# Attention with a mixture of experts on one core: scores of the smaller blocks up to nine steps ahead of their products

## The chip, the core and the metric

The kernel runs on one core of one Trainium2 chip. Its time is the device time of one execution in microseconds (us); the kernel before took 785.13 us, the median of three runs (784.42 to 788.86). Five queues run side by side and meet only at semaphores: TensorE (PE, with its weight loads shown apart as PEld), VectorE (DVE), ScalarE (ACT), GpSimd (POOL) and SyncE (SP), which only issues DMAs here. Within a queue the order is the program's.

## What is computed

One transformer layer on 4096 tokens of 256 numbers, in fp32: a causal attention with one head, and then a mixture of 8 experts of which each token takes its best 2.

```python
x = x + attn(layernorm(x))        # softmax over all earlier tokens, scale 1/16
x = x + moe(layernorm(x))         # top 2 of 8 experts, 256 -> 512 -> 256, with biases b1, b2
...
scores = jnp.einsum('bqd,bkd->bqk', Q, K) * scale
scores = jnp.where(causal, scores, -jnp.inf)
attn = jax.nn.softmax(scores, axis=-1)
...
h = jax.nn.relu(jnp.einsum('ebsd,edh->ebsh', xm, W1) + b1[:, None, None, :])
y = jnp.einsum('ebsh,ehd->ebsd', h, W2) + b2[:, None, None, :]
```

## The kernel before

**Units.** Queries are taken in 16 blocks of 256. The k-th block worked on is block b = `ORDER[k]`: 0, 1, 2, 15, and then 14 down to 3. Block b meets the keys in b + 1 units of 256 keys, 136 units in all, in the order `UNITS`. One unit is one tile of scores and one product with the values. Every matmul is done as three (high times high, high times low, low times high), so scores of a unit are 12 matmuls on PE (line 537) and its product 12 more (lines 640, 642 and 644).

**What a unit goes through.** PE makes its scores in one of two PSUM buffers; ACT copies them to a slot of a ring in SBUF (`save_scores`, L854); DVE takes them into the running maximum of the block (`running_max`, L1053; for a block's first unit a mask and a maximum, L1041 and L1048; after a block's last one the two halves, L1061). When all units of the block are in, PE transposes the maximum (`transpose_max`, L615), DVE reduces it to one number per query (`max_of_queries`, L1065), PE spreads that over the partitions (`spread_max`, L621) and ACT copies it (`save_max`, L860). Only then the block's units can be finished: DVE subtracts the maximum (`shift`, L1079; two instructions for a first unit, L1074 and L1075), ACT takes the exponential (`exps`, L864) and its high part (`p_high`, L870), DVE the low part (`p_low`, L1008 into `ring_lo`), and PE multiplies with the values (`weigh_values`). The ring has 21 slots (`SLOTS`), so a unit's scores wait in a slot until its product is done.

**The order.** It is written out ahead of time in steps 0 to 155. `PV_STEP` gives the step of each unit's product, `SC_STEP` that of its scores, `MAX_STEP` that of a block's transposed maximum, and all queues run the same loop over steps. From step 26 on there is a product in every step; scores are missing in one step between two blocks and in the last steps. In step s DVE makes, in this order, the output of a finished block (`attention_out`, L1089 to L1098; step `OUT_STEP`, the step of the next block's first product) and its statistics, one step later the choice of experts (`choose`, L1121 on), two more steps later the slots of the routed rows (`slots`, L1143 on, step `R_STEP`); then `max_of_queries`, `p_low` of the unit whose product is in step s + 1, `shift` of the one in step s + 3, `running_max` of the scores of step s, and low parts of expert weights (`w1_low`, `w2_low`, L1008 into `w_lo`). The product of a block's first unit writes the PSUM from which `attention_out` reads, so it waits for the `logit` of the block before (L1098). After the 13th block DVE also makes a first table of the experts' rows (`first_table`, L1163 to L1179, in step 144).

**Other steps that hang on the same numbers.** Expert weights are loaded by SP where the keys and values of finished blocks lay: W1 of a place once the last scores with its keys are made (`W_LAST`, `W1_FREE` from `SC_STEP`, `W1_STEP`), split three steps later (`W1_WAIT`); W2 from `PV_STEP`. W1 of the two parked experts comes back by POOL (L1521, `fetch_w1`). The biases b1 and b2 (L477, L480) go where the ring lay and are loaded in the step in which the last unit of those slots has had its product (`B1_AFTER`, `B2_AFTER`, worked out from `ring_slots`). In step 148 SP loads W2 of the last expert and the rows of the first 8 tiles of the experts' stage (L454); in step 150 it loads the residual of the last block (L408). The experts' stage begins when the last block's `attention_out` is done and both biases have landed; it runs over 71 tiles of 128 routed rows.

## Time and profile before

| what | us |
|---|---|
| median of three runs | 785.13 (784.42 to 788.86) |
| the profiled execution, its own time | 790.41 |
| span from its first to its last instruction | 788.4 |
| start and blocks with gaps in the order (steps 0 to 25) | 0 to about 137 |
| attention with a product in every step (26 to 155) | about 137 to 522 |
| experts' stage | about 522 to 788 |

Busy shares of the span: PE 93%, PEld 88%, DVE 71%, ACT 53%, POOL 38%. These are averages over stages with different limits, so the table by stretches in the section of rows says more. A row of a timeline gives start, duration, engine, line, operation and tiles; square brackets give the idle time of that queue just before and what ended it. Consecutive instructions overlap a little, so what an instruction costs its queue is the distance to the next start. Idle times of PE are read at its weight loads (PEld), which go ahead of each matmul. The profiled execution is some 5 us longer than the median run; differences between before and after are worked out within it and then set off against the median.

### The profile page before, as it was taken

The numbers are of one execution on the slowest core, as the hardware profiler recorded it, in microseconds if no ns is written. First come the engines' busy times: TensorE is split into PE (matmuls) and PEld (weight loads), VectorE is DVE, ScalarE is ACT, GpSimd is POOL, SyncE is SP. The second block draws the span as 40 slices with busy tenths as digits, with TensorE's granted clock in tenths as the row PEclk, the third lists the DMA queues.
The fourth block names the chain that finished last, engine by engine and source line by source line (L and its number), as shares of the span: only waits on it lengthen the run. The fifth ranks groups of instructions, "written<-read, shape, count | busy, mean of one in ns | idle before, by whom it ended". The sixth has DMA issues, their size and how long they took to land.

```text
span 788.4 us, 18209 instructions
## 1 busy us (share of the span) xinstructions
PE 733.1 (93%) x5534; PEld 695.7 (88%) x5535; DVE 563.0 (71%) x1429; ACT 416.5 (53%) x837; POOL 298.9 (38%) x456
## 2 busy tenths in 40 slices
PE   6877689999999999999999998789999999999994
PEld 5867689999999999999999998679988889899894
DVE  3696546779787877787877878867757666666662
ACT  4465555666676666566766656634433333433332
POOL 6066520003223131322423443635656444344443
PEclk9999879999999999999999999999999999999998
DMA  9101100212322111111114121774545654545443
GB/s 293 55 20 63 55 28 28 81 56 79 118 80 73 41 41 42 41 54 56 42 57 172 55 95 41 218 238 62 92 73 100 125 81 76 80 69 79 73 70 41
DMA packets 49454, 63.98 MB, mean 81 GB/s; under 512 B 5088, under 2 KB 41696, under 8 KB 49120
## 3 DMA queue, kind: packets, MB, share of 16 engines
q1 hardware_dynamic: 33328, 39.36, 16.8%
q0 software_dynamic: 15232, 23.09, 15.6%
q8 instruction: 43, 0.70, 0.4%
q10 hardware_dynamic: 816, 0.53, 0.2%
q14 instruction: 35, 0.29, 0.1%
HBM read 34.63 MB, written 28.34 MB: 80 GB/s over the span
## 4 chain that ended last, share of the span: by engine, by line
PE 71%; DVE 11%; issue 5%; DMA 4%; POOL 4%; ACT 2%; SPq 1%; POOLq 1%; DVEq 0%; ACTq 0%
PE ps L537 44%; PE ps L640 7%; PE ps L644 7%; PE ps L642 7%; PE ps L762 3%; PE ps L607 2%; DMA out<-y_sb,xf 2%; DVE x L1094 2%; DVE pair_max L1053 1%; POOL xg_rows L1514 1%; DMA x<-in_L_attn_in_features 1%; DMA xg_rows<-start 1%; DVE ring L1079 1%; POOL out L1555 1%; DVE stat L1015 1%
## 5 line engine op out<-in xcount | busy, mean ns | idle before, releaser
L640 PE MATMUL ps<-v_hi,p_hi 128*128 128x266 f32 x528 | 156.9, 297 | 10.9 <-DVE ring_lo L1008 5.6
L1555 POOL DMA_INDIRECT out<-y_sb,xf x71 | 110.9, 1562 | 132.0 <-ACT y_sb L977 71.5
L537 PE MATMUL ps<-q_hi,xt_hi 128*128 128x256 f32 (+1 forms) x544 | 155.1, 285 | 0.0
L537 PE MATMUL ps<-q_lo,xt_hi 128*128 128x256 f32 (+1 forms) x544 | 154.7, 284 | 0.0
L537 PE MATMUL ps<-q_hi,xt_lo 128*128 128x256 f32 (+1 forms) x544 | 154.7, 284 | 0.0
L644 PE MATMUL ps<-v_hi,ring_lo 128*128 128x266 f32 x528 | 151.4, 287 | 0.0
L642 PE MATMUL ps<-v_lo,p_hi 128*128 128x264 f32 x528 | 150.8, 286 | 0.0
L1008 DVE TENSOR_TENSOR ring_lo<-ring,p_hi 128x512 fp32r<-128x512 f32 (+1 forms) x136 | 91.0, 669 | 41.9 <-ACT p_hi L870 41.6
L854 ACT COPY ring<-ps 128x512 f32<-128x512 f32 (+1 forms) x136 | 78.1, 574 | 77.4 <-PE ps L537 77.3
L640 PEld LDWEIGHTS ps<-v_hi,p_hi 128*128 128x128 f32 x528 | 100.2, 190 | 16.4 <-DVE ring_lo L1008 7.6
L537 PEld LDWEIGHTS ps<-q_lo,xt_hi 128*128 128x128 f32 x544 | 105.0, 193 | 0.0
L537 PEld LDWEIGHTS ps<-q_hi,xt_lo 128*128 128x128 f32 x544 | 104.9, 193 | 0.0
L537 PEld LDWEIGHTS ps<-q_hi,xt_hi 128*128 128x128 f32 x544 | 104.8, 193 | 0.0
L870 ACT CAST p_hi<-ring 128x512 fp32r<-128x512 f32 (+1 forms) x136 | 82.7, 608 | 35.8 <-PE ps L644 35.0
L642 PEld LDWEIGHTS ps<-v_lo,p_hi 128*128 128x128 f32 x528 | 101.0, 191 | 0.0
L968 ACT ACTIVATE ht_hi<-ps 128x512 fp32r<-128x512 f32 x71 | 42.5, 598 | 110.5 <-PE ps L762 110.4
L644 PEld LDWEIGHTS ps<-v_hi,ring_lo 128*128 128x128 f32 x528 | 100.3, 190 | 0.0
L1473 POOL TENSOR_SCALAR x_var<-mv 128x2 f32<-128x2 f32 x16 | 6.1, 383 | 227.6 <-DVE mv L1111 227.4
L537 PE MATMUL ps<-w_hi,ht_hi 128*128 x284 | 85.8, 302 | 0.1
L864 ACT ACTIVATE ring<-ring 128x512 f32<-128x512 f32 (+1 forms) x136 | 84.6, 622 | 1.6 <-DVE ring L1079 0.7
L1079 DVE TENSOR_TENSOR ring<-ring,max_all 128x512 f32<-128x512 f32 x120 | 82.1, 684 | 0.0
L1053 DVE TENSOR_TENSOR pair_max<-ring,pair_max 128x512 f32<-128x512 f32 x105 | 72.4, 689 | 12.4 <-ACT ring L854 11.1
(211 smaller groups left out, 1681.5 us busy)
## 6 DMA issues: line engine op xcount, KB each, us to landing
xf<-xg_rows SPq DMA_DIRECT2D x71, 130.0 KB, 2.5
w_lo<-in_L_ffn_W SPq DMA_DIRECT2D x16, 512.0 KB, 3.8
x<-in_L_attn_in_features SPq DMA_DIRECT2D x16, 256.0 KB, 2.7
out<-x SPq DMA_DIRECT2D x16, 256.0 KB, 2.2
ring<-in_L_attn_in_features SPq DMA_DIRECT2D x14, 256.0 KB, 6.9
w_hi_parts<-w_hi SPq DMA_DIRECT2D x4, 512.0 KB, 2.9
w_lo_parts<-w_lo SPq DMA_DIRECT2D x4, 512.0 KB, 3.9
b_sb<-in_L_ffn_b SPq DMA_DIRECT2D x1, 2048.0 KB, 8.4
```

Source lines behind the costliest of these rows:

```text
L537: ins = nc.tensor.matmul(dst, a, b, start=start and k == 0, stop=stop and k == n - 1, skip_group_check=not check)
L640: nc.tensor.matmul(ps_o[:, j], hi, v_hi[:, kt], start=i == 0 and n == 0, stop=False, skip_group_check=True)
L642: nc.tensor.matmul(ps_o[:, j, 0:VL], hi, v_lo[:, kt], start=False, stop=False, skip_group_check=True)
L644: ins = nc.tensor.matmul(ps_o[:, j], lo, v_hi[:, kt], start=False, stop=end, skip_group_check=True)
L854: copy(slot(u), ps_s[:, u % 2, 0:width(u)]).then_inc(scores_saved, 1)
L864: nc.scalar.activation(slot(u), slot(u), ACT.Exp, scale=SCALE).then_inc(exp_done, 1)
L870: copy(p_hi[:, u % 2, 0:width(u)], slot(u)).then_inc(p_hi_done, 1)
L968: nc.scalar.activation(ht_hi[:, u % 2].rearrange("p c n -> p (c n)"), f_h[:, u % 2], ACT.Relu).then_inc(ht_hi_done, 1)
L1008: return V.tensor_tensor(dst, src, high.bitcast(F32), ALU.subtract)
L1053: ins = V.tensor_tensor(pair_max[:], to3(slot(u), 2 * P), so_far, ALU.max)
L1079: ins = V.tensor_tensor(to3(slot(u), 2 * P), to3(slot(u), 2 * P), m, ALU.subtract)
L1555: G.indirect_dma_start(out=out, out_offset=bass.IndirectOffsetOnAxis(ap=xf[:, u, C_TOK:C_TOK + 1].bitcast(U32), axis=0), in_=y_sb[:, u], i ...
```

## The change

`SC_STEP` of the blocks after block 15 is made anew. Before, the last scores of a block lay LEAD + 1 = 6 steps ahead of the block's first product; now they lie `min(LEAD + 4, SLOTS - ORDER[k] - 1)` = up to 9 steps ahead, less for the large blocks, since the ring has 21 slots. The transposed maximum follows two steps behind the block's last scores, and spreading it, which came one step after it, gets its own table at the old place.

```diff
-        scores[u] = products[first(k)] - LEAD - 1 - (last(k) - u)
+
+        ahead = min(LEAD + 4, SLOTS - ORDER[k] - 1)
+        scores[u] = products[first(k)] - ahead - (last(k) - u)
...
-MAX_STEP = [PV_STEP[first(k)] - 4 for k in range(NP2)]
+MAX_STEP = [min(PV_STEP[first(k)] - 4, SC_STEP[last(k)] + 2) for k in range(NP2)]
+SPREAD_STEP = [PV_STEP[first(k)] - 3 for k in range(NP2)]
...
-                for k in at_step(MAX_STEP, s - 1):
+                for k in at_step(SPREAD_STEP, s):
                     spread_max(k)
...
-                for k in at_step(MAX_STEP, s - 1):
+                for k in at_step(SPREAD_STEP, s):
                     save_max(k)
```

The tables that come out: products keep their steps. Scores up to unit 36 keep theirs; from unit 64 on each comes three steps earlier (one or two between). Steps without scores were 37, 52, 66, 79, 91, 102, 112, 121, 129, 136, 142 and 147 to 155; they are 76, 88, 99, 109, 118, 126, 133, 139 and 144 to 155. `OUT_STEP` stays 42, 57, 71, 84, 96, 107, 117, 126, 134, 141, 147, 152. The W1 splits move from steps 57, 84, 107, 126 and 141 to 55, 81, 104, 123 and 138, and POOL's two W1 fetches from 145 and 147 to 142 and 144. The ring is dealt out anew, and with it b1's load moves from step 122 to 147 and b2's from 150 to 153. Lines of the changed kernel are 3 higher.

DVE from step 140 on, before: the low part of a W2 (128x1024) ends step 140; `attention_out` opens step 141, which ends with the maximum of block 4's last unit and the low part of a W1 (128x2x512); `choose` (L1121) opens step 142.

```order
L1008 TENSOR_TENSOR ring_lo<-ring,p_hi 128x384
L1079 TENSOR_TENSOR ring<-ring,max_all 128x512
L1053 TENSOR_TENSOR pair_max<-ring,pair_max 128x512
L1008 TENSOR_TENSOR w_lo<-w_lo,w_hi 128x1024
L1089 RECIPROCAL inv_sum<-ps 128x2
...
L1111 BN_AGGR mv<-stat 128x2 x2
...
L1053 TENSOR_TENSOR pair_max<-ring,pair_max 128x512
L1061 TENSOR_TENSOR block_max<-pair_max 128x256
L1008 TENSOR_TENSOR w_lo<-w_lo,w_hi 128x2x512
L1121 MAX top<-logit 128x8 x2
```

The same place now, from step 140:

```order
L1068 TENSOR_REDUCE q_max<-ps 128x2
L1011 TENSOR_TENSOR ring_lo<-ring,p_hi 128x384
L1082 TENSOR_TENSOR ring<-ring,max_all 128x512
L1044 TENSOR_TENSOR ring<-ring,causal 128x2x128
L1051 TENSOR_TENSOR block_max<-ring 128x256
L1011 TENSOR_TENSOR w_lo<-w_lo,w_hi 128x1024
L1092 RECIPROCAL inv_sum<-ps 128x2
...
L1114 BN_AGGR mv<-stat 128x2 x2
...
L1056 TENSOR_TENSOR pair_max<-ring,pair_max 128x512
L1124 MAX top<-logit 128x8 x2
```

The W1 split and block 4's last maximum have left step 141 (they are in 138); block 4's maximum over queries and block 3's masked first unit have come into step 140, ahead of the W2 split and of `attention_out`.

SP from the store of the 14th block's output (step 147), before:

```order
L413 DMA out<-x 128x2x256
L430 DMA w_lo<-in_L_ffn_W 128x4x256
L453 TENSOR_LOAD tab_i
...
L454 DMA xf<-xg_rows 128x260
L480 DMA b_sb<-in_L_ffn_b 128x2048
L408 DMA x<-in_L_attn_in_features 128x2x256
```

and now:

```order
L416 DMA out<-x 128x2x256
L480 DMA b_sb<-in_L_ffn_b 128x4096
L433 DMA w_lo<-in_L_ffn_W 128x4x256
L456 TENSOR_LOAD tab_i
...
L457 DMA xf<-xg_rows 128x260
L411 DMA x<-in_L_attn_in_features 128x2x256
L416 DMA out<-x 128x2x256
L483 DMA b_sb<-in_L_ffn_b 128x2048
```

b1 (2 MB) has come in ahead of the last W2 and of the rows; b2 (1 MB) has gone behind the last residual and a store.

## Rows read from the trace of the kernel before

**Rows 1.** Stretches: length, busy PE, PEld, DVE, ACT, POOL (count), PE clock, DMA share, GB/s

```profile
360.00:405.00 45.00, 44.87 (x371) 44.41 (x370) 35.85 (x78) 28.84 (x54) 12.13 (x18) 1.00 0.13 43
475.00:490.00 15.00, 12.43 (x103) 11.72 (x102) 13.53 (x36) 9.64 (x18) 4.32 (x7) 1.00 0.12 38
```

**Rows 2.** Chain that ended last (start, us, what): scores of two neighbouring steps

```profile
155.93 1.42 PE ps L537 x12
158.83 1.43 PE ps L537 x12
```

**Rows 3.** Waits of PE's weight loads, 140 to 475: us, times, longest

```profile
PEld ps L640 <- DVE logit L1098: 2.8, 9, 0.3
PEld ps L640 <- DVE ring_lo L1008: 2.6, 5, 1.4
```

**Rows 4.** The same, 475 to 520

```profile
PEld ps L640 <- DVE ring_lo L1008: 5.0, 7, 1.6
PEld ps L640 <- DVE logit L1098: 4.7, 3, 1.8
```

**Rows 5.** Timeline of PE's weight loads: products that waited

```profile
235.07 0.19 PEld L640 LDWEIGHTS ps<-v_hi,p_hi 128*128 128x128 f32 x1 [1.38 <-DVE ring_lo L1008]
494.59 0.19 PEld L640 LDWEIGHTS ps<-v_hi,p_hi 128*128 128x128 f32 x1 [0.92 <-DVE ring_lo L1008]
501.10 0.19 PEld L640 LDWEIGHTS ps<-v_hi,p_hi 128*128 128x128 f32 x1 [1.70 <-DVE logit L1098]
```

**Rows 6.** Timeline of PE: first score matmul after the product of step 140

```profile
478.45 0.28 PE L537 MATMUL ps<-q_hi,xt_hi 128*128 128x256 f32 x1
```

**Rows 7.** Timeline of DVE from step 140 to step 145

```profile
478.41 1.22 DVE L1008 TENSOR_TENSOR w_lo<-w_lo,w_hi 128x1024 fp32r<-128x1024 f32 x1
479.55 0.17 DVE L1089 RECIPROCAL inv_sum<-ps 128x2 f32<-128x2 f32 x1
...
483.12 0.68 DVE L1053 TENSOR_TENSOR pair_max<-ring,pair_max 128x512 f32<-128x512 f32 x1
...
484.25 1.22 DVE L1008 TENSOR_TENSOR w_lo<-w_lo,w_hi 128x1024 fp32r<-128x1024 f32 x1
...
487.79 0.41 DVE L1065 TENSOR_REDUCE q_max<-ps 128x2 f32<-128x256 f32 x1
488.13 0.71 DVE L1008 TENSOR_TENSOR ring_lo<-ring,p_hi 128x512 fp32r<-128x512 f32 x1
...
489.36 0.41 DVE L1041 TENSOR_TENSOR ring<-ring,causal 128x256 f32<-128x256 f32 x1
...
490.25 0.18 DVE L1143 TENSOR_TENSOR junk<-ps,hot 128x32 f32<-128x32 f32 x1
...
493.85 0.69 DVE L1008 TENSOR_TENSOR ring_lo<-ring,p_hi 128x512 fp32r<-128x512 f32 x1
```

**Rows 8.** Timeline of ACT: the second norm of block 6, and the last maximum copied

```profile
485.56 1.09 ACT L877 ACTIVATE rows<-x,x_bias,x_rstd 128x256 f32<-128x256 f32 x2 [1.69 <-POOL x_bias L1478]
...
506.46 0.37 ACT L860 COPY max_all<-ps 128x256 f32<-128x256 f32 x1 [0.49 <-DVE ring L1079]
```

**Rows 9.** Timeline of DVE: output of the last block

```profile
521.08 0.88 DVE L1094 SCALAR_TENSOR_TENSOR x<-ps,inv_sum,x 128x256 f32<-128x256 f32 x2 [1.01 <-DMA x<-in_L_attn_in_features]
```

**Rows 10.** Timeline of SP, from step 148

```profile
502.51 0.37 SPq L430 DMA_DIRECT2D w_lo<-in_L_ffn_W  x1
```

**Rows 11.** DMA issues, 415 to 430: size of each, us to landing

```profile
b_sb<-in_L_ffn_b SPq DMA_DIRECT2D x1, 2048.0 KB, 8.4
w_lo<-in_L_ffn_W SPq DMA_DIRECT2D x1, 512.0 KB, 9.1
```

**Rows 12.** The same, 500 to 523

```profile
b_sb<-in_L_ffn_b SPq DMA_DIRECT2D x1, 1024.0 KB, 6.4
```

**Rows 13.** Timeline of PE's weight loads: a wait early in the kernel

```profile
70.99 0.42 PEld L554 LDWEIGHTS ps<-ident,ring 128*128 128x128 f32 x4 [2.75 <-DVE xt_lo L1008]
```

**Rows 14.** Stretch behind that wait, columns as in rows 1

```profile
71.92:75.33 3.41, 3.41 (x17) 3.41 (x17) 3.31 (x9) 1.42 (x3) 2.71 (x7) 0.50 0.22 78
```

## The prediction

> **What bounds the kernel now.** I read the stretches first, then PE's waits in them, then the rows around the longest waits. In the middle of the attention PE is busy 44.87 us of 45 and DVE 35.85 [rows 1]: PE sets the pace, a step is 158.83 - 155.93 = 2.90 us, of which scores take 1.43 and a product the other 1.47 [rows 2]. From 140 to 475 us PE's weight loads waited for DVE only 2.8 + 2.6 us [rows 3]. From 475 to 490 it is the other way round: DVE is busy 13.53 of 15 us, PE 12.43 [rows 1], and from 475 to 520 PE waits 5.0 + 4.7 us for DVE's `p_low` and `logit` [rows 4]. So the attention has a long body in which PE is last and a tail, from about step 140, in which DVE is last. The change takes no work out. It moves scores and their maxima up to three steps ahead, past this border. What leaves the tail is worth its DVE time there; what enters the body costs its PE time.
>
> **The body, steps 37 to 139.** Blocks ahead of unit 37 keep their steps. (a) The W1 splits leave the steps in which `attention_out` stands (57, 84, 107, 126). The longest wait, 1.38 us [rows 5], came two steps after step 57, in which both a W1 and a W2 split and `attention_out` stood; a split costs DVE 479.55 - 478.41 = 1.14 [rows 7], so 0.25 stays there. The other four `p_low` waits, 2.6 - 1.38 = 1.2 together [rows 3], stood behind such a split or in a step without scores, and go. Gain 1.13 + 1.2, about 2.35. (b) Step 126 now has no scores but does have `attention_out`. The nine `logit` waits are 0.3 each [rows 3] because 1.43 of scores run beside `attention_out`; there it is 0.3 + 1.43 = 1.7. Loss 1.4. (c) Steps 109 and 118, one or two after an `attention_out`, lose their scores too, beside `choose`. Such a step before cost at most a wait of the smaller kind of rows 3, up to about 0.5; I take 0.65 for both, between 0 and 1. (d) At steps 37, 51 and 64 a block's first masked maximum now stands one step ahead of the transposes of the maximum before it, whose buffer it overwrites: DVE waits for PE, with the next step's `p_low` queued behind. PE then still has a product and scores, 1.47 + 1.43 = 2.90 us, ahead of the product that needs that `p_low`, and DVE has about 0.45 (half of the masked maximum, 489.36 to 490.25 [rows 7]) + at most 0.69 (`q_lo`, as long as the 128x512 `p_low`) + 0.34 (`q_max`, 487.79 to 488.13) + 0.7, together 2.2. It fits; price 0, up to 0.5 each if it doesn't. Body: -2.35 + 1.4 + 0.65 = -0.3.
>
> **PE's work moved ahead.** By the end of the product of step 140 PE has now made two units of scores more (131 and 132). In the body nothing hides them: 2 x 1.43 = +2.9. In the tail, where they were, they ran while DVE was last, so taking them away returns nothing by itself.
>
> **The tail, steps 140 to 147.** Before, the product of step 140 ended at 478.45 [rows 6] and that of step 147 could begin at 501.10 [rows 5]: 22.65 us. DVE came to `attention_out` 1.10 after that end (479.55). Now `q_max` of block 4 stands in step 140, and it can't begin until the transposes, which PE makes right ahead of the product. From there DVE makes `q_max` 0.34, `p_low` and `shift` 1.23 (488.13 to 489.36), the masked maximum 0.89 and the W2 split 1.14, together 3.60, against 1.47 of product: it comes to `attention_out` 2.2 after the end (with 0.1 for the semaphore). From `attention_out` to the product of step 147 it was 501.10 - 479.55 = 21.55. Out of that go the last maximum of block 4 (483.12 to 484.25, 1.13), the W1 split 1.14, `q_max` 0.34 and the masked maximum 0.89 [rows 7]; `q_max` of block 3 comes in, 0.34: -3.15. Not all of it comes through. ACT stood 1.69 us idle until POOL had the bias of block 6 [rows 8], with `p_high` of step 144 queued behind; that was beside the W1 split that is now gone. Between 0 and 1.14 of it shows up as a wait of DVE; I take 0.6. So 21.55 - 3.15 + 0.6 + 2.2 = 21.2 instead of 22.65: **-1.45**. DVE stays last: steps 144 and 145 have no scores, DVE's slots and first table take 493.85 - 490.25 = 3.60 there [rows 7], and the wait of 0.92 [rows 5] becomes about 3.
>
> A sentence of the Trainium skill speaks against this part: "Perfetto Trace Analysis", section Optimization Strategy, says of a kernel whose most contended engine changes over time that interleaving those regimes can help. The change does the opposite, it takes PE's work out of the stretch where DVE is contended. Rows 1 and 4 show the two regimes; by that rule the whole 2.9 is lost, as the sum has it.
>
> **Steps 147 to the experts' stage.** `q_max` of block 3 is gone from step 148, -0.34: the copy of that maximum on ACT ended behind DVE's `shift` [rows 8], which comes that much earlier. The last `attention_out` waited 1.01 for the residual [rows 9], loaded behind 1 MB of b2. Now b2 goes behind it, and POOL's 2 MB of W1 come some three steps earlier: -1.0. Beyond that stage the experts' tiles follow each other as before, so what the start gains the end gains.
>
> **b1 and b2.** b1 moves from a quiet place to the head of the tail's loads. There it took 8.4 to land, and the 0.5 MB load issued right after it 9.1 [rows 11]. The last W2, issued at 502.51 [rows 10] behind it, would then land near 502.5 + 9.1 = 511.6, before ACT's split in step 152; price 0, at most 1. b2 is issued after the product of step 152, about 514 on the old clock; with 6.4 [rows 12] it lands at 520.5, and the first bias is added about 1.3 after the last `attention_out` can begin (521.08 - 1.01 = 520.07 [rows 9], less 0.34), at 521. Price 0 in the forecast, with half a microsecond to spare; the other end is a rival.
>
> **Sum.** -0.3 + 2.9 - 1.45 - 0.34 - 1.0 = -0.2 us. The profiled execution (span 788.4, time 790.41) is 5 us longer than the median; I find nothing moved that stands in one alone, so 785.13 - 0.2 = **784.9**.
>
> **Rivals.**
> *Faster: the body swallows the scores.* If scores that run further ahead let PE work through its waits in the body, all 2.8 + 2.6 [rows 3] go and nothing new comes: -5.4 + 2.9 - 1.45 - 1.34 = -5.3, 779.8. For it: those waits are PE's only ones. Against: a `logit` wait comes from the product's own buffer and no lead removes it. Chance 0.09.
> *Slower: b2 is late.* b1, W2, the rows, the residual and a store now stand in one queue ahead of b2, and DVE's first bias waits for both. At b1's own rate (2 MB in 8.4 us, 0.25 MB/us [rows 11]) 2 + 0.5 + 1 + 0.25 + 0.25 + 1 MB need 20.4 us from step 147's store, 501, so 521.5, or 0.5 late; if POOL's W2 fetches (2 MB, begun at the same time) take half of the engines during b2's 1 MB, another 4 to 5. It decides once b2 lands later than 1.3 us after the last product: time from 785.4 to 790.4, typically 789. Against it: the 6.4 of rows 12, with the same fetches near. Chance 0.13. The Trainium skill, "DMA: Bandwidth & Descriptors", section Queues, rings and completion order, says an engine takes turns between the rows of queues that have work and begins the descriptors of one row in order. By that rule the W1 fetches of before, on POOL's row, only halved the speed of SP's loads, while b1 on SP's own row holds all of them back; the 9.1 behind b1 agrees.
> *Clock.* After a wait of 2.75 us PE ran at half clock for 3.41 us (granted 0.50, 1.2 instead of 2.4 GHz) [rows 13, 14]; from 475 to 490, where PE waits for DVE, it stayed at 1.00 [rows 1]. The new wait of 3 us at step 145 may bring that back: products there take up to 3.41 / 2 = 1.7 longer, 786.6. Chance 0.16.
>
> **How the numbers follow.** Forecast 0.62, faster rival 0.09, b2 0.13, clock 0.16. A measurement of this kernel can tell about 0.5%, 3.9 us, from no change. The forecast and the clock lie within it; the faster rival outside; b2 mostly outside: faster 0.09, same 0.79, slower 0.12. The range: the body may give -2.35 (none of b to d) or +2 (all of them), the tail's hidden wait 0.6 either way, and the runs before lay up to 3.7 apart from their median; 781.5 to 789.5 takes in the clock and half of the b2 cases.
>
> **What the profile after would show.** Right: PE busy as before in the body with the product after step 126's `attention_out` waiting about 1.7, no 1.38 wait near 235; the product of step 140 ends 2 to 3 us later than 478.45; a wait near 3 us in step 145; the product of step 147 about 1 us later than 501.10; no wait of the last `attention_out` for its residual; and the first bias within 0.5 us of 522.5. Wrong: the product of step 147 earlier than 500 (the body hid the scores), DVE waiting for a bias load, a half clock around 495 to 500, or new `p_low` waits behind steps 38, 52 and 65.

## The result and the profile after

The changed kernel takes 800.31 us (median of 5 executions, 792.84 to 800.82) against 786.5 for the kernel before (5, 784.42 to 788.86). The ratio is 1.0155 [1.0114, 1.0197]: slower beyond the noise, by 12.2 us by the ratio and 13.8 by the medians, outside the range of 781.5 to 789.5. Executions of one kernel differ, with the clock that TensorE is granted: the profiled one of the changed kernel is the fastest of its five (792.84, span 790.9, mean clock .983), the other four ran at .970 to .974. So I compare the two traces stage by stage, and the medians only with medians.

The marks are the starts of `attention_out` on DVE (its RECIPROCAL into `inv_sum`) in steps 42, 134, 141 and 147 and of the last one, then the first `h_sb` of the experts' stage. Times between marks, in us, of one profiled execution each; "half" is the time between step 42 and the first `h_sb` in which the granted clock was 0.50 (1.2 instead of 2.4 GHz). The kernels below are those of the experiments; each ratio is to executions of the kernel before on the same chip beside them, whose medians were 786.5 to 787.7.

| kernel | median (lowest to highest, count) | ratio to before | 42 to 134 | 134 to 141 | 141 to 147 | 147 to last | last to `h_sb` | `h_sb` to end | half |
|---|---|---|---|---|---|---|---|---|---|
| before | 786.5 (784.42 to 788.86, 5) | | 274.7 | 22.4 | 20.1 | 20.3 | 2.6 | 265.9 | 0 |
| after | 800.31 (792.84 to 800.82, 5) | 1.0155 [1.0114, 1.0197] | 281.6 | 23.9 | 19.0 | 20.0 | 3.1 | 266.1 | 6.8 |
| e1_last3_old | 793.56 (792.05 to 794.74, 6) | 1.0099 [1.0074, 1.0123] | 278.7 | 22.4 | 20.0 | 20.3 | 1.7 | 265.5 | 3.4 |
| e2_last3_new | 799.66 (795.57 to 801.24, 6) | 1.0167 [1.0138, 1.0196] | 278.4 | 23.9 | 19.0 | 20.0 | 8.6 | 267.5 | 6.4 |
| e3_w1_old | 799.33 (795.22 to 802.64, 6) | 1.0168 [1.0134, 1.0203] | 282.0 | 23.4 | 19.8 | 24.2 | 1.7 | 266.6 | 13.7 |
| e4_filled | 797.31 (791.82 to 800.41, 6) | 1.0150 [1.0122, 1.0178] | 280.0 | 23.9 | 17.7 | 20.0 | 2.4 | 265.7 | 0 |
| f1_bias_eighth | 792.00 (787.29 to 798.26, 12) | 1.0066 [1.0038, 1.0095] | 282.6 | 23.9 | 20.2 | 20.0 | 1.5 | 262.1 | 13.7 |
| g1_before_eighth | 785.08 (781.94 to 786.06, 12) | 0.9960 [0.9937, 0.9983] | 274.7 | 22.4 | 20.0 | 20.3 | 1.5 | 263.6 | 0 |
| w1_wait_2 | 794.99 (792.47 to 800.25, 6) | 1.0110 [1.0078, 1.0141] | 278.1 | 23.4 | 20.3 | 20.0 | 4.5 | 267.1 | 6.8 |
| lead_5 | 796.01 (792.93 to 800.43, 6) | 1.0118 [1.0085, 1.0150] | 279.8 | 23.0 | 20.4 | 22.1 | 2.7 | 267.0 | 6.8 |
| f2_eighth_filled | 788.82 (786.84 to 792.41, 12) | 1.0021 [1.0002, 1.0040] | 279.9 | 23.9 | 17.6 | 20.0 | 1.5 | 261.5 | 0 |
| f3_eighth_filled_w1 | 787.55 (783.50 to 789.29, 12) | 0.9998 [0.9971, 1.0024] | 278.0 | 23.4 | 17.6 | 20.0 | 1.5 | 263.0 | 0 |
| lead_7 | 800.93 (798.24 to 804.70, 6) | 1.0173 [1.0140, 1.0205] | 281.6 | 24.8 | 20.1 | 20.7 | 2.9 | 267.6 | 13.7 |
| before_w1_wait_2 | 793.88 (791.70 to 798.73, 6) | 1.0092 [1.0057, 1.0128] | 280.7 | 24.4 | 19.6 | 20.3 | 2.3 | 264.1 | 10.2 |
| before_b1_late | 790.76 (786.41 to 791.91, 12) | 1.0036 [1.0017, 1.0055] | 274.7 | 22.4 | 20.1 | 24.4 | 1.7 | 266.0 | 6.8 |
| before_b1_b2_late | 791.02 (786.33 to 794.67, 12) | 1.0047 [1.0025, 1.0068] | 274.7 | 22.4 | 20.1 | 24.9 | 1.8 | 264.4 | 3.4 |
| before_w1_wait_4 | 788.10 (782.35 to 790.61, 12) | 1.0000 [0.9976, 1.0023] | 273.5 | 22.4 | 21.7 | 20.3 | 1.7 | 266.9 | 3.4 |

From step 42 to the first `h_sb` the change costs 347.6 - 340.1 = 7.5 us in the profiled executions, and by step 42 it has made one unit of scores more (42 against 41 copied by ACT), 1.43 us of PE, so some 8.9 in all. The traces differ by only 2.4 because the changed kernel's profiled execution got to step 42 in 177.3 us instead of 182.5, with 10.2 us of half clock on the way instead of 20.5; up to step 36 the two kernels issue the same.

The stretches, as in rows 1, with the two in which the clock fell. PE's busy time in the middle of the body fell from 44.87 to 44.27 of 45 us, and in the tail DVE rose from 13.53 to 14.25 of 15:

```profile
360.00:405.00 45.00, 44.27 (x364) 43.58 (x363) 35.31 (x80) 27.57 (x53) 9.53 (x16) 1.00 0.07 25
475.00:490.00 15.00, 12.43 (x99) 11.79 (x99) 14.25 (x38) 10.17 (x21) 6.32 (x10) 1.00 0.15 47
...
435.96:439.37 3.41, 3.41 (x18) 3.41 (x18) 2.15 (x12) 1.23 (x3) 2.55 (x7) 0.50 0.07 24
497.40:500.81 3.41, 3.41 (x17) 3.41 (x17) 2.08 (x5) 1.53 (x3) 2.52 (x3) 0.50 0.23 81
```

What PE's weight loads waited for (us, times, longest), first from 140 to 475 as in rows 3, then from 475 to 522 as in rows 4. In the body the waits for `logit` rose from 2.8 to 6.6 us, one of them alone 3.2; those for `ring_lo` fell only from 2.6 to 2.3:

```profile
PEld ps L643 <- DVE logit L1101: 6.6, 9, 3.2
PEld ps L643 <- DVE ring_lo L1011: 2.3, 5, 0.8
...
PEld ps L643 <- DVE ring_lo L1011: 6.8, 7, 3.4
PEld ps L643 <- DVE logit L1101: 5.6, 3, 2.4
```

Four of them in PE's timeline are the products of steps 126, 141, 145 and 147. Rows 5 had 0.92 and 1.70 for the last two, and step 141 waited 1.20 before:

```profile
434.81 0.19 PEld L643 LDWEIGHTS ps<-v_hi,p_hi 128*128 128x128 f32 x1 [3.24 <-DVE logit L1101]
...
484.27 0.19 PEld L643 LDWEIGHTS ps<-v_hi,p_hi 128*128 128x128 f32 x1 [2.42 <-DVE logit L1101]
...
497.00 0.19 PEld L643 LDWEIGHTS ps<-v_hi,p_hi 128*128 128x128 f32 x1 [3.42 <-DVE ring_lo L1011]
...
503.27 0.19 PEld L643 LDWEIGHTS ps<-v_hi,p_hi 128*128 128x128 f32 x1 [1.39 <-DVE logit L1101]
```

Behind the first and the third the clock fell to half (435.96 and 497.40 above), behind the second it did not.

DVE ahead of step 126 shows why it was late: step 123 begins with 2.75 us idle for ACT's `p_high` (ACT and PE are at the spread of the maximum, which stands in step 123), then a W1 and a W2 split follow in that same step, 2.36 together, and `attention_out` starts only at 433.33:

```profile
425.08 0.69 DVE L1011 TENSOR_TENSOR ring_lo<-ring,p_hi 128x512 fp32r<-128x512 f32 x1 [2.75 <-ACT p_hi L873]
...
427.04 2.36 DVE L1011 TENSOR_TENSOR w_lo<-w_lo,w_hi 128x1024 fp32r<-128x1024 f32 x2
...
433.33 0.16 DVE L1092 RECIPROCAL inv_sum<-ps 128x2 f32<-128x2 f32 x1
```

The end of the attention, DVE: the last `attention_out` no longer waits for its residual (1.01 before, rows 9), but 1.38 us pass behind `logit` before the first instruction of the experts' stage, which stands behind DVE's wait for both bias tables:

```profile
522.05 0.88 DVE L1097 SCALAR_TENSOR_TENSOR x<-ps,inv_sum,x 128x256 f32<-128x256 f32 x2
522.84 0.35 DVE L1101 SCALAR_TENSOR_TENSOR logit<-ps,inv_sum,x_logit 128x8 f32<-128x8 f32 x2
524.57 0.22 DVE L1331 SCALAR_TENSOR_TENSOR gsel<-xf,tile_e 128x1 f32<-128x1 f32 x1 [1.38 <-issue]
```

SP's timeline of that stretch gives the issue of b2, 516.32, and the DMA issues (KB, us to landing) its 7.2 us, so it landed at 523.5. SP had waited 0.9 us for PE's product of step 152 before it issued b2. DVE goes on 1.07 us behind the landing, since two loads of a word into a register stand behind that wait in its program; the first starts at 523.5 (the row of L378 gives least, median and longest ns, first and last start). The last W2 took 9.5 us to land and the rows 3.0, so in this execution b1 ahead of them made neither much later than before (8.7 and 4.7):

```profile
503.41 0.46 SPq L480 DMA_DIRECT2D b_sb<-in_L_ffn_b  x1
504.67 0.37 SPq L433 DMA_DIRECT2D w_lo<-in_L_ffn_W  x1
506.31 8.11 SPq L457 DMA_DIRECT2D xf<-xg_rows  x8
...
516.32 0.35 SPq L483 DMA_DIRECT2D b_sb<-in_L_ffn_b  x1
```

```profile
b_sb<-in_L_ffn_b SPq DMA_DIRECT2D x1, 2048.0 KB, 9.2
xf<-xg_rows SPq DMA_DIRECT2D x8, 130.0 KB, 3.0
b_sb<-in_L_ffn_b SPq DMA_DIRECT2D x1, 1024.0 KB, 7.2
...
w_lo<-in_L_ffn_W SPq DMA_DIRECT2D x1, 512.0 KB, 9.5
```

```profile
SPq L483 <- PE ps L647: 0.9, 1, 0.9
```

```profile
L378 DVEq TENSOR_LOAD <-tab_words x9: 312/318/559, 523.5 to 743.4; - x9
```

### The profile page after: what moved, and what is told of

The parts are those of the page before. It is cut to its first block, busy times and chain, and to the rows that moved or that the text cites. A ratio compares the mean times of both kernels' runs of the same rounds, so it can differ in the third digit from the quotient of the medians.

```text
span 790.9 us, 18209 instructions
## 1 busy us (share of the span) xinstructions
PE 731.3 (92%) x5534; PEld 693.8 (88%) x5535; DVE 561.8 (71%) x1429; ACT 415.2 (52%) x837; POOL 295.5 (37%) x456
## 4 chain that ended last, share of the span: by engine, by line
PE 69%; DVE 12%; issue 5%; POOL 4%; DMA 4%; ACT 3%; POOLq 1%; DVEq 0%; SPq 0%; ACTq 0%
PE ps L540 43%; PE ps L643 7%; PE ps L647 6%; PE ps L645 6%; PE ps L765 3%; DVE pair_max L1056 2%; PE ps L610 2%; DVE x L1097 2%; DVE ring L1082 1%; DVE ring_lo L1011 1%; POOL xg_rows L1517 1%; DMA out<-y_sb,xf 1%; DMA b_sb<-in_L_ffn_b 1%; POOL out L1558 1%; DVE stat L1018 1%
## 5 line engine op out<-in xcount | busy, mean ns | idle before, releaser
L1517 POOL DMA_INDIRECT xg_rows<-rows,slot_i x64 | 69.9, 1093 | 27.5 <-issue 14.6
## 6 DMA issues: line engine op xcount, KB each, us to landing
x<-in_L_attn_in_features SPq DMA_DIRECT2D x16, 256.0 KB, 3.0
out<-x SPq DMA_DIRECT2D x16, 256.0 KB, 2.2
ring<-in_L_attn_in_features SPq DMA_DIRECT2D x14, 256.0 KB, 7.1
```

The lines of the kernel that those rows point to most:

```text
L1517: G.indirect_dma_start(out=xg, out_offset=bass.IndirectOffsetOnAxis(ap=slot_i[:, j, c:c + 1].bitcast(U32), axis=0), in_=rows[:, j, :], in_ ...
```

## The experiments

The letters A, B, C and the word rival mean in each quotation what that quotation says.

**Parts of the change alone.** e1 keeps the new lead for blocks at places below 13 and gives the last three their old one; e2 is the reverse.

```diff
-        ahead = min(LEAD + 4, SLOTS - ORDER[k] - 1)
+        ahead = min(LEAD + 4, SLOTS - ORDER[k] - 1) if k < 13 else LEAD + 1      # e1
+        ahead = min(LEAD + 4, SLOTS - ORDER[k] - 1) if k >= 13 else LEAD + 1     # e2
```

> The changed kernel, but the last three blocks (5, 4 and 3) keep the old lead of 6 steps; the larger blocks run ahead as changed. Step 126 still has no scores (nor have 127 and 128), the tail from step 130 on has them where they were, and the W1 split of step 138 is back in 141. Theory A (the loss is PE's waits for VectorE that lost their cover, at steps 126, 141 and 145, together 9.1 us in the trace of the changed kernel against 2.4 before, and the half clock behind them): the wait at 126 stays near 3.2, with one stretch of half clock behind it; 145 goes back to about 0.9 and 141 to about 1.2; 791 us. Theory B (the W1 splits now stand in the steps in which a maximum is spread, 123 and 138, and make VectorE late): 123 still has it, so 126 stays at 3.2 here too; 791. Theory C (b1 and b2 land late): b2 is issued at step 151 here instead of 153, so everything comes back: 787.

> The other half: only the last three blocks (5, 4 and 3) run nine steps ahead, all larger blocks keep the old lead. Step 126 has scores again; steps 133, 139 and 144 to 155 have none. Theory A: no wait over 1 us up to step 140, then about 2.4 at 141 and 3.4 at 145 with a half clock behind; 792 to 795 us. Theory B: the W1 split in 138, where a maximum is spread, is what makes 141 late, the one of 124 is harmless; 141 at 2.4, but 145 no more than before plus its lost cover. Theory C: b2 is issued at step 155, two later than in the changed kernel, so VectorE waits for its bias some 4 to 6 us longer than the 1.4 seen there: 800 or more from this alone.

e1 costs 0.99%, 7 to 8 us: the body alone is dear. A and B foresaw 791 us, C 787, so late bias loads alone are not the cause. From step 134 on its stages are those of before, and its b1 is loaded in step 132, long landed when the tail begins. The body shows the same long wait at step 126 (3.2 us) as the change:

```profile
PEld ps L643 <- DVE logit L1101: 6.5, 9, 3.2
PEld ps L643 <- DVE ring_lo L1011: 2.9, 6, 0.8
```

e2 costs 1.67%, as much as the whole change, so the two parts don't add up; e2 also brings something that the change doesn't have. Its b2 is issued at 521.04, in step 155 behind the product of step 154 and not in step 153, and DVE waits for it five times as long as in the changed kernel (6.88 us against 1.38). C, which expected that, came nearest (800 or more; A said 792 to 795):

```profile
523.86 0.35 DVE L1101 SCALAR_TENSOR_TENSOR logit<-ps,inv_sum,x_logit 128x8 f32<-128x8 f32 x2
531.09 0.22 DVE L1331 SCALAR_TENSOR_TENSOR gsel<-xf,tile_e 128x1 f32<-128x1 f32 x1 [6.88 <-issue]
```

**The W1 splits where they were.** The scores' lead stays as changed, the steps of W1's loads are written out, and the splits follow them: step 123's moves to 126, those at 81 and 104 to 84 and 107, 55 to 57, 138 to 141. POOL's two W1 fetches go back to steps 145 and 147 with them.

```diff
-W1_FREE = [max(SC_STEP[W_LAST[e]], V_STEP[-1]) + 1 for e in range(E)]
+W1_FREE = [147, 145, 138, 123, 104, 81, 54, 25]
```

> The changed kernel with all W1 loads, splits and fetches in the steps of the kernel before (splits in 57, 84, 107, 126 and 141), scores as changed. Theory B: the wait at step 126 falls from 3.24 to 1.7, since nothing makes VectorE late in 123, and that at 141 from 2.4 to 1.2; about 3 us and their half clock less than the changed kernel: 794 or less. Theory A: 126 keeps at least 1.7 and the splits, back behind the outputs of blocks, bring back 1.4 at step 59 and a few tenths at 86, 109 and 128; 145 keeps 3.4 and gets the W1 split of 141 on top, 4 or more: 798 to 801, no gain.

A's forecast held (798 to 801). The wait at step 126 falls from 3.24 to 2.25, and the time doesn't: the 1.38 us near 235 are back, step 145 waits 4.01, and the rows of the experts' first tiles come late (9.4 us from issue to landing, 3.0 in the changed kernel). Their transposes stand on PE ahead of the last products, so the products wait with them (147 to last: 24.2 instead of 20.0):

```profile
520.91 0.29 PEld L610 LDWEIGHTS ps<-ident,xf 128*128 128x128 f32 x2 [2.22 <-DMA xf<-xg_rows]
```

**PE kept busy in the three waits.** Matmuls whose result nothing reads, 20, 16 and 24 of them, stand ahead of the products of steps 126, 141 and 145.

```diff
+FILL = {126: 20, 141: 16, 145: 24}
...
+                for _ in range(FILL.get(s, 0)):
+                    nc.tensor.matmul(ps[:, 6, 0:2 * P], v_hi[:, 0, 0:P], v_hi[:, 0, 0:2 * P], start=True, stop=True,
+                                     skip_group_check=True)
```

> The changed kernel with matmuls on TensorE that nobody reads, put right ahead of the products of steps 126 (20), 141 (16) and 145 (24), which wait 3.24, 2.42 and 3.42 us there: 0.12 us each, so 2.4, 1.9 and 2.9 us of work inside waits. If part of the loss is the half clock that follows such waits (theory A), TensorE stays at full clock behind them, the mean granted clock of the runs rises from 0.970 to 0.974 towards 0.98, and the kernel with more work is 3 to 8 us faster than the changed one: 792 to 797. If the clock has no part in it, the time stays at 800 or gets longer by what the fillers stick out.

The clock stays at 1.00 behind both places (the granted clock is the third number from the end), and the stages get shorter than the changed kernel's by 1.6 us (42 to 134) and 1.2 us (141 to 147):

```profile
437.00:441.00 4.00, 3.37 (x29) 3.33 (x29) 3.62 (x19) 1.20 (x3) 1.93 (x4) 1.00 0.19 66
498.00:501.50 3.50, 3.19 (x26) 3.14 (x26) 3.13 (x8) 1.57 (x3) 2.89 (x3) 1.00 0.40 134
```

The medians say 3.0 less, the ratios 1.0150 against 1.0155: by the time alone this run is inconclusive, and most of the loss is elsewhere.

**The bias loads cut.** Only expert 0's row is loaded and added, in the changed kernel (f1) and, as a control, in the kernel before (g1).

```diff
-                    sp.dma_start(b1_sb[:], b1[None, :, :].to_broadcast([P, E, H])).then_inc(fb_loaded, 16)
+                    sp.dma_start(b1_sb[:, 0:1], b1[None, 0:1, :].to_broadcast([P, 1, H])).then_inc(fb_loaded, 16)
...
-                                b1_sb[:, bass.ds(e, 1), :].rearrange("p a n -> p (a n)"), ALU.add).then_inc(h_done, 1)
+                                b1_sb[:, 0:1, :].rearrange("p a n -> p (a n)"), ALU.add).then_inc(h_done, 1)
```

(b2 likewise. The row that is added is now a fixed one, where a register chose it before.)

> The changed kernel, but of both bias tables only the row of expert 0 is loaded (256 KB instead of 2 MB, 128 KB instead of 1 MB) and added for every expert. Same instructions and the same places in SP's queue. Theory A (the loads of the tail, now in one row behind b1, are late by an amount that differs between executions; the profiled one paid 1.4 us at the first bias): the first h_sb comes right behind the last product, b2 lands before the last attention_out, the mean clock of the executions rises from .972 to about .978, median 793 to 796.5. Theory B (all of the loss lies before step 147: two units of scores more in the body, the waits of steps 126, 141 and 145 and the half clock behind them): at most the 1.4 us of the profiled execution goes, median 798.5 to 800.

> The kernel before with the same cut (only expert 0's row of both bias tables loaded, and added for every expert). There b1 is loaded some 80 us before the tail, and b2 landed ahead of its first use. Theory A and B: within 1.5 us of the kernel before, 785 to 788. If it gets faster by more than 2 us, the loads cost something in the kernel before too, and what the cut gives in the changed kernel must be reduced by it.

f1 is 8.3 us below the changed kernel by the medians, 0.89% (7.0 us) by the ratios; the control gains 1.9 or 0.40% (3.1 us), all of it behind the last `attention_out`, from 2.6 + 265.9 to 1.5 + 263.6. The control's gain needn't be the loads': in the kernel before, DVE stood idle 9.5 us ahead of `h_sb` between 530 and 788 us with nothing to wait for in the profile, and with the fixed row of g1 that is gone. f1 and g1 both have the fixed row, so what is left between their gains, 4 to 6 us, is the part of the change's loss that hangs on the bias loads, although f1's profiled execution has more half clock in the attention (13.7) than the changed kernel's.

**Both cures, and the splits moved as well.** f2 is f1 with e4's matmuls, f3 is f2 with `W1_WAIT = 2`; w1_wait_2 is the changed kernel with that alone, its splits at steps 54, 80, 103, 122 and 137.

```diff
-W1_WAIT, W2_WAIT = 3, 4
+W1_WAIT, W2_WAIT = 2, 4
```

> The changed kernel with W1_WAIT = 2 instead of 3: each W1 split stands one step earlier, so those of steps 123 and 138, which are also the steps in which ACT's max copy waits for PE's spread, move to 122 and 137. Theory A (step 126 waited 3.24 us, not 1.7, because the spread delays ACT's p_high in step 123 and the W1 and W2 splits of that step then push DVE's attention_out back): the wait in step 126 falls to 1.2 to 2.2, that of step 141 (2.42) to 1 to 1.7, no half clock behind step 126; median 795 to 798. Rival (DVE is as late wherever the splits stand, since the work of steps 122 to 126 is the same): the wait of step 126 stays at 2.8 to 3.3, median 799 to 801.

> The changed kernel with the bias loads cut to expert 0's row (as in f1_bias_eighth) and the unread matmuls ahead of the products of steps 126, 141 and 145 (as in e4_filled). Theory A (the loss is three separate things: more waiting and PE work in the attention, the half clock behind the new waits, and the bias loads that come late): both gains add up, 800.3 - 6.4 - 3.0 - 1.9 (what the cut gave in the kernel before) = 789, 787 to 791. Rival (the two cures work on the same time, since the loads are late only where the clock fell): no more than f1_bias_eighth alone, 791 to 793.

> As f2_eighth_filled, and W1_WAIT = 2. Theory A: the 3.5 us that W1_WAIT = 2 took off between attention_out of steps 42 and 134 held 1.7 of half clock that the filling takes away already, so 1.5 to 2 more go: 785.5 to 789. What is left above g1_before_eighth (785.1) is the scores' own time on PE and the waits that the missing scores leave, 1 to 4 us. Rival: nothing more than f2_eighth_filled.

In w1_wait_2 the 2.75 us of idle time in step 123 are gone, the W1 split of step 122 having been put into it (0.78 and 0.74 us are left around it), and `attention_out` of step 126 comes 254.1 us after that of step 42 instead of 256.0: the product's wait is 2.25. The median falls by 5.3 us, to the edge of the forecast:

```profile
422.33 1.23 DVE L1011 TENSOR_TENSOR w_lo<-w_lo,w_hi 128x1024 fp32r<-128x1024 f32 x1 [0.78 <-ACT w_hi L895]
424.30 0.69 DVE L1011 TENSOR_TENSOR ring_lo<-ring,p_hi 128x512 fp32r<-128x512 f32 x1 [0.74 <-ACT p_hi L873]
...
431.20 0.16 DVE L1092 RECIPROCAL inv_sum<-ps 128x2 f32<-128x2 f32 x1
```

So step 126 lies just above what was expected (1.2 to 2.2); step 141 waited 2.26 and not 1 to 1.7, with half clock behind it, and the bias wait grew to 2.81 us. f2 gave 788.82, as the sum of the two cures foretold (789); f3 gave 787.55. So by the ratios 1.0155 goes to 1.0066 without the bias bytes, 1.0021 with PE filled, 0.9998 with the splits moved, and 0.9960 would be the kernel before with the same cut. The step from f2 to f3 lies within the noise by itself. What stays, 0.38% or 2.5 to 3 us, I take for the change's own price, the scores' time on PE and the waits that are left; no run takes these apart. In f2 DVE goes straight from `logit` to the experts' stage:

```profile
522.98 0.35 DVE L1105 SCALAR_TENSOR_TENSOR logit<-ps,inv_sum,x_logit 128x8 f32<-128x8 f32 x2
523.24 0.21 DVE L1335 SCALAR_TENSOR_TENSOR gsel<-xf,tile_e 128x1 f32<-128x1 f32 x1
```

**Other leads.** `LEAD` and `LEAD + 2` in place of `LEAD + 4` (the kernel before has `LEAD + 1`).

> The changed kernel with LEAD instead of LEAD + 4, so scores run one step less ahead than in the kernel before, not three more; the maxima still stand two steps behind the scores where that is earlier. Theory A (a unit of scores moved into the body costs its 1.43 us of PE there, and gives nothing back in the tail): one unit leaves the body, step 42 to step 134's product is 1.4 shorter than before, and the tail, where DVE is last, takes the unit beside its own work: 784 to 787 against 786.6. Rival (the steps without scores set the price: each of them that meets attention_out or a split makes PE wait): the gaps fall on other steps and the time goes either way by the number that meets attention_out; 788 to 792 if most do.

> The changed kernel with LEAD + 2 instead of LEAD + 4: scores one step more ahead than before, not three. Step 126 keeps its scores; step 141 loses them; b1 is loaded behind step 140 instead of 147, b2 behind step 154 instead of 153. Theory A (the price is made of steps: a step with attention_out that lost its scores, and loads that came into the tail): the wait of step 126 stays below 1 us, that of step 141 is 2 to 2.5; between attention_out of steps 42 and 134 274.5 to 276.5 (274.7 before, 281.6 as changed); the bias b2 is as late as in the changed kernel or later: 788 to 794. Rival (the price goes with the number of steps ahead): a third to a half of the change's 13 us in every stretch, so 277 in that stretch, 791 to 793.

Neither forecast held. With a lead of 5 the maxima's transposes stand one step behind the last scores, and PE waits for the masked maximum ten times, a wait that the kernel before doesn't have. With a lead of 7 the W1 splits fall on steps 56, 83, 106, 125 and 140, each right ahead of an `attention_out`: the products of steps 57, 84, 107 and 126 wait 2.06 us each, although these steps have their scores, and step 141, which lost its scores, 4.63. First lead_5's waits from 140 to 475, then DVE and PE of lead_7 in steps 140 and 141:

```profile
PEld ps L618 <- DVE block_max L1064: 10.2, 10, 2.1
PEld ps L643 <- DVE logit L1101: 2.8, 9, 0.3
```

```profile
484.81 2.36 DVE L1011 TENSOR_TENSOR w_lo<-w_lo,w_hi 128x1024 fp32r<-128x1024 f32 x2 [0.24 <-ACT w_hi L895]
487.08 0.16 DVE L1092 RECIPROCAL inv_sum<-ps 128x2 f32<-128x2 f32 x1
...
488.57 0.29 PEld L643 LDWEIGHTS ps<-v_hi,p_hi 128*128 128x128 f32 x1 [4.63 <-DVE logit L1101]
```

**The splits moved in the kernel before.** One step ahead (`W1_WAIT = 2`: steps 56, 83, 106, 125, 140) and one behind (`W1_WAIT = 4`: 58, 85, 108, 127, 142), nothing else.

> The kernel before with W1_WAIT = 2 alone: the W1 splits leave the steps of attention_out (57, 84, 107, 126, 141) for the steps ahead of them, with nothing else moved. This is the gain that the prediction's term (a) counted on (2.35 us in the body) by itself. Theory: the wait of 1.38 us near 235 goes, the five waits for ring_lo fall from 2.6 to below 1: 784 to 786 against 787. Rival: the splits make the next attention_out late all the same: 786.5 to 787.5.

> The kernel before with W1_WAIT = 4: each W1 split one step behind attention_out's step (58, 85, 108, 127, 142) instead of in it. One step ahead of attention_out cost 2.06 us each (before_w1_wait_2); theory (what counts is the DVE work that stands ahead of the next attention_out, and a split behind it has the longest time to be made up): the 1.38 us wait near 235 goes, 785 to 787. Rival (the step behind attention_out is as full as its own): the wait only moves a step, 786.5 to 788.

One step ahead costs 0.92%, some 7 us; neither forecast (784 to 787.5 together) held. Within a step the split stands behind the step's other work, so a split of step 57 came behind that step's `attention_out`, while a split of step 56 is the last thing ahead of it and delays it. The waits for `ring_lo` go, as the sum's term (a) had it (2.6 to 0.6), but those for `logit` rise from 2.8 to 9.8, four of them to 2.06. The waits from 140 to 475, and DVE at step 126:

```profile
PEld ps L640 <- DVE logit L1098: 9.8, 9, 2.1
PEld ps L640 <- DVE ring_lo L1008: 0.6, 1, 0.6
```

```profile
433.91 1.23 DVE L1008 TENSOR_TENSOR w_lo<-w_lo,w_hi 128x1024 fp32r<-128x1024 f32 x1 [0.55 <-ACT w_hi L892]
435.05 0.17 DVE L1089 RECIPROCAL inv_sum<-ps 128x2 f32<-128x2 f32 x1
```

One step behind, the wait near 235 goes (42 to 134: 273.5 instead of 274.7), and the gain is given back in the tail, behind the split of step 142: the product of step 145 waits 2.50 instead of 0.92, with half the clock behind it (141 to 147: 21.7 instead of 20.1). The time is 1.0000 [0.9976, 1.0023], its median of 788.10 just above both forecasts, and no kernel of the study is shown faster than before with all its work:

```profile
491.51 0.19 PEld L640 LDWEIGHTS ps<-v_hi,p_hi 128*128 128x128 f32 x1 [2.50 <-DVE ring_lo L1008]
```

```profile
493.00:496.41 3.41, 3.41 (x19) 3.41 (x18) 2.47 (x5) 0.95 (x2) 3.10 (x3) 0.50 0.22 79
```

**The bias loads late in the kernel before.** b1 in step 147 (instead of 122), and b2 in step 153 (instead of 150), each behind the product of the step before.

```diff
-        B1_AFTER = products_until(0, 4 * E * H)
+        B1_AFTER = 127
...
-        B2_AFTER = products_until(4 * E * H + 16 * DC * P, 4 * E * H + 16 * DC * P + 4 * E * D)
+        B2_AFTER = 133          # before_b1_b2_late only
```

> The kernel before, with b1 alone loaded where the change loads it (behind the product of step 147 instead of 122); scores, maxima, splits and b2 stay. Theory A (about 6 us of the loss are the bias loads that came into the tail's queue, above all b1's 2 MB at its head): 791 to 794 against 787. Rival 1 (b2's later issue does it): within 1.5 us of 787. Rival 2 (the loads are late only because the attention around them changed): within 1.5 us of 787 as well, but then before_b1_b2_late too.

> The kernel before with both bias loads where the change has them (b1 behind step 147, b2 behind step 153 instead of 150), nothing else moved. Theory A: 792 to 795, 0 to 2 more than with b1 alone. Rival 1 (b2's place does it): 791 to 794, with before_b1_late unchanged. Rival 2 (the loads need the changed attention to be late): within 1.5 us of 787.

b1's place alone costs 0.36% (3.0 us by the medians), half of what A expected, and b2's adds nothing that can be told apart (0.47%). But b1 meets other loads here than in the changed kernel: POOL's two W1 fetches are issued from 496.83 on, right ahead of b1 (499.29), where the change has them at 488.21, 15 us ahead of it (503.41). The W2 load and the rows issued behind b1 land 13.8 and 11.0 us after their issue (8.7 and 4.7 in the tail of the kernel before), the transposes of the rows hold PE up in front of the last products (147 to last 24.4 instead of 20.3), and the clock falls to half for 6.8 us. It is the same in e3, with its fetches from 503.16 on and b1 at 506.02 (rows 9.4, W2 13.2). DMA issues from 498 to 516, PE's wait, and the first fetch here and in the changed kernel:

```profile
b_sb<-in_L_ffn_b SPq DMA_DIRECT2D x1, 2048.0 KB, 13.6
xf<-xg_rows SPq DMA_DIRECT2D x8, 130.0 KB, 11.0
...
w_lo<-in_L_ffn_W SPq DMA_DIRECT2D x1, 512.0 KB, 13.8
```

```profile
514.77 0.29 PEld L607 LDWEIGHTS ps<-ident,xf 128*128 128x128 f32 x2 [2.48 <-DMA xf<-xg_rows]
...
496.83 0.79 POOL L1521 DMA_DIRECT2D w_hi<-w_hi_parts  x1
...
488.21 0.84 POOL L1524 DMA_DIRECT2D w_hi<-w_hi_parts  x1 [0.30 <-issue]
```

## Why the prediction was wrong

Point by point, the profiled executions, each stage against the sum's own working.

1. **Body, up to the end of the product of step 140.** From `attention_out` of step 42 it took 478.45 - 182.5 = 296.0 before and 480.46 - 177.3 = 303.2 after: 7.2 more. The sum gave -0.3 and one unit of scores, 1.43 (the other was made before step 42), 1.1: 6.1 missed. This is the step that failed first. PE's waits for DVE between these two points went from 5.4 to 9.7 and not to 5.1 (4.6 of the 6.1), and half clock behind step 126 took 1.6 (281.6 against 280.0 when filled).
 - Term (b), step 126, was priced at 1.7 from the length of the missing scores, as if `attention_out` would start when it did before. It measured 3.24, because DVE came there late: the spread step and two splits, all in step 123. Without the W1 split in that step it is 2.25 (e3 and w1_wait_2), so the split is worth 1.0 of the 1.5 missed; the rest isn't isolated. I had seen the splits move away from `attention_out` and had not asked what else stood in the steps that they moved to.
 - Term (a), -2.35 from the splits that leave `attention_out`'s steps, came out at -0.3 in the `ring_lo` waits (2.6 to 2.3 up to 475), and the `logit` waits other than step 126's rose by 0.6 (6.6 - 3.24 against 2.8). The 1.38 us near 235 did go; step 57 took 0.71 in its place. before_w1_wait_2 shows that a step's distance decides the sign: the same splits one step ahead of `attention_out` cost 2.06 us each.
 - Term (c), 0.65 between 0 and 1, was about right in kind: the waits for `ring_lo` behind steps 107 and 117 are 0.8 at most. Term (d), priced at 0, came out so: no wait stands behind steps 38, 52 and 65.
2. **PE's work moved ahead, +2.9.** Right, and two pairs of traces show it. From `attention_out` of step 42 to that of step 134 the changed kernel makes two units of scores more than e1, with the same waits of PE for DVE (8.5 us against 8.6) and the same 3.4 us of half clock, and takes 281.6 - 278.7 = 2.9 us longer. e2 makes two more than the kernel before and takes 278.4 - 274.7 = 3.7 longer, 0.9 of it in waits (5.5 against 4.6), which leaves 2.8. The rule of the Trainium skill quoted there ("Perfetto Trace Analysis", Optimization Strategy) agrees in direction with these 2.9 us.
3. **Tail, -1.45.** `attention_out` came 2.32 us behind the end of the product of step 140 (482.78 - 480.46; 2.2 was said). From there to the product of step 147 it took 20.49, not 19.0, so the stage took 22.81 and gained nothing. With PE filled it is 503.33 - 484.1 = 19.2: the sum of DVE's work was off by 0.2, the wait at step 145 was as said (3.42, about 3), and the half clock behind it, which stood among the rivals, took the gain away.
4. **Residual, -1.0.** The last `attention_out` didn't wait for it any more, right. But from the product of step 147 to the first `h_sb` 21.55 us passed instead of 21.40, and not 20.06: 1.5 us late, by **b2**, priced at 0. It was issued at 516.32 and not about 514, since SP waits for the product of step 152 and the tail came late, and it took 7.2 us and not 6.4; behind it came DVE's two register loads, about 1 us, that no step of the sum had. That rival had a chance of 0.13 and called for 785.4 to 790.4. Its condition, b2 more than 1.3 us behind the last product, is what the trace shows (523.5 against 521.5). Its reason, b1 at the head of one long queue, shows at most in the 0.8 us that b2 took longer: b1 landed at 512.6, before b2 was issued, and the W2 and the rows behind b1 took 9.5 and 3.0 us. (Its 5 MB at the rate of rows 11, 8.4 us for 2 MB, are 21.0 us and not 20.4.) By the rule of the Trainium skill quoted with it ("DMA: Bandwidth & Descriptors", Queues, rings and completion order), b1 at the head of SP's own row holds back the loads behind it while POOL's row takes turns with it; the 11.0 and 13.8 us of before_b1_late, with POOL's fetches right ahead of b1, agree. What I had not seen is that where the rows are late too, PE, which transposes them ahead of the last products, waits with them; that happened in before_b1_late and e3, not in the trace of the changed kernel.
5. **Clock.** Given 0.16 and one place; it fell at steps 126 and 145, and step 126's place was not in the list. I treated b2 and the clock as alternatives to the forecast; they happened together, and one can bring the other, as the clock also fell at a wait for late rows (e3 at 519.83, before_b1_late at 512.77).
6. **The other executions.** Points 1, 3 and 4 miss 9.2 us (6.1 + 1.6 + 1.5), which with the forecast's -0.2 gives, to rounding, the 8.9 of the traces. The median is some 13.8 above before. The other four executions had a granted clock of .970 to .974 over the whole span, against .983 in the traced one; of some 798 us that is 7 to 10 us of PE's time more, about the 7.5 between the median execution (800.31) and the traced one (792.84). Where they lost it, and that late loads had a part in it, is argued from f1 and f2, which take it away, from e1, whose b1 lands early and whose six executions lie within 2.7 us, and from the traces of e2, e3 and w1_wait_2, where those waits are 6.88, 2.22 and 2.81; it isn't shown in the executions themselves. before_b1_late gives 3 us to b1's place, f1 against g1 4 to 6 to both loads in the changed kernel, and the changed kernel's own trace only the 1.4 us of DVE's wait; since b1 meets POOL's fetches in the first and not in the others, these are not one price, and what makes up the 4 to 6 stays open.

## What to carry to other kernels

When work leaves a crowded step, list all that stands in the steps where it lands, and place it by its distance ahead of the operation that the bound engine waits for, not by the crowd that it leaves. A gap opened on a bound engine has to be priced with the clock behind it, and a buffer that is held longer pushes back what is loaded into its place; in before_b1_late and e3 that held up everything queued behind it too. Rivals that share a cause (a late engine, a late load, a fallen clock) shouldn't be given chances as if only one could happen.

## What the runs showed of the hardware

The clock's fall doesn't go by the length of the wait alone. Behind four waits of 2.06 us each in before_w1_wait_2 it fell once (at 226.71, for 3.41 us), in lead_7 once of four (381.10); behind 2.25 us at step 126 it fell in e3, not in w1_wait_2; behind 2.42 it stayed in the changed kernel and fell in f1 at the same place. With unread matmuls in the wait it was 1.00 at all three places of e4, f2 and f3, in one profiled execution each.

DVE went on about 0.1 us after a load that it waited for: the residual of the last block, issued at 513.06 and 7.9 us in flight, landed at 521.0 in the kernel before, and DVE used it at 521.08 (rows 9). The 1.07 us between b2's landing and DVE's next instruction in the changed kernel (523.50 to 524.57) are something else, DVE's two loads of a word into a register (0.56 and 0.32 us), which stand behind the wait in the program. In the kernel before the wait had nothing to wait for, the loads ran beside `attention_out`, and DVE went from `logit` to the experts' stage without a gap. So what stands behind a wait in program order, though it doesn't need the data, is paid with the wait; no run moves the loads ahead of it.
